# Shift rows split before the turn, a new order of the attention, and rotation straight from PSUM

**Profiler page.** One profiled execution on the slowest core, in us unless ns is written; L12 is line 12 of the kernel. 1 busy time (PEld: TensorE's weight loads), 2 busy tenths in 40 slices (PEclk: granted clock), 3 DMA queues, 4 the chain that ended last, 5 costly groups with the idle time before them and its releaser, 6 DMA issues.

```text
span 103.1 us, 1638 instructions; the slowest of 8 cores (100.3 to 103.1 us)
## 1 busy us (share of the span) xinstructions
PE 85.6 (83%) x552; PEld 44.1 (43%) x552; DVE 74.1 (72%) x196; ACT 39.5 (38%) x86; POOL 49.6 (48%) x97
## 2 busy tenths in 40 slices
PE   5907999888578398979999999898999897999930
PEld 1206985653255063434433353442233524534920
DVE  4747239489999878888997898975202785799991
ACT  5201233100237406756640885876880002083400
POOL 7929993755458700015240455444751059407450
PEclk9995579999999999999999999999999999999999
DMA  2989930000000362663720720600000000000012
GB/s 23 237 236 308 330 130 0 0 0 3 0 6 3 120 172 66 178 178 53 188 50 10 189 35 11 182 27 1 1 0 6 0 0 0 3 0 0 0 44 57
DMA packets 4390, 7.34 MB, mean 71 GB/s; under 512 B 1115, under 2 KB 3035, under 8 KB 4382
## 3 DMA queue, kind: packets, MB, share of 16 engines
q1 hardware_dynamic: 4238, 7.04, 24.9%
q10 hardware_dynamic: 144, 0.20, 1.1%
HBM read 6.15 MB, written 1.05 MB: 70 GB/s over the span
## 4 chain that ended last, share of the span: by engine, by line
PE 39%; DVE 27%; DMA 15%; issue 5%; SPq 4%; POOL 4%; ACT 3%; POOLq 1%; DVEq 0%
PE psum L553 37%; DMA q_st<-neg 6%; DMA xs<-in_x 6%; POOL rstd L367 4%; DMA qD<-parts 3%; DVE zs L1184 3%; DVE stats L857 3%; DVE mix L1170 2%; DVE hs L1010 2%; ACT probs L535 2%; SPq L326 1%; DVE mv L862 1%; SPq L339 1%; DVE rest L1033 1%; DVE mx L1057 1%
## 5 line engine op out<-in xcount | busy, mean ns | idle before, releaser
L1057 DVE TENSOR_REDUCE mx<-psum 128x2 f32<-128x1024 f32 (+3 forms) x32 | 25.1, 821 | 4.6 <-PE psum L553 4.0
L443 POOL TENSOR_SCALAR_AFFINE_SELECT probs<-probs 128x256 f32<-128x256 f32 (+1 forms) x40 | 14.7, 367 | 27.5 <-ACT probs L535 26.3
L535 ACT ACTIVATE probs<-psum 128x512 f32<-128x512 f32 x40 | 21.3, 600 | 12.1 <-PE psum L553 12.0
L553 PE MATMUL psum<-still 128*128 128x512 bf16 x51 | 15.4, 421 | 1.3 <-DVE still L851 1.3
L553 PE MATMUL psum<-q_st,k_st 128*128 128x384 bf16 (+2 forms) x64 | 13.3, 302 | 2.0 <-DMA q_st<-neg 1.1
L367 POOL TENSOR_TENSOR rstd<-ve,half 128x2 f32<-128x2 f32 (+1 forms) x12 | 8.0, 673 | 13.0 <-DVE ve L867 13.0
L553 PE MATMUL psum<-probs,vaug 128*18 128x512 f32 (+3 forms) x128 | 11.0, 437 | 0.0
L553 PEld LDWEIGHTS psum<-q_st,k_st 128*128 128x128 bf16 x64 | 4.9, 97 | 9.6 <-ACT probs L535 2.9
L553 PEld LDWEIGHTS psum<-still 128*128 128x128 bf16 x51 | 5.2, 108 | 7.8 <-issue 3.6
L553 PE MATMUL psum<-k_rows,q_rows 32*128 32x512 bf16 (+3 forms) x64 | 8.5, 302 | 0.0
L553 PE MATMUL psum<-experts_sb,x3T 128*128 128x512 f32 (+1 forms) x24 | 8.5, 489 | 0.0
(11 more groups left out here) (163 smaller groups left out, 144.6 us busy)
## 6 DMA issues: line engine op xcount, KB each, us to landing
q_st<-qD SPq DMA_DIRECT2D x4, 288.0 KB
k_st<-kD SPq DMA_DIRECT2D x12, 96.0 KB
late_sb<-in_late SPq DMA_DIRECT2D x1, 896.0 KB, 11.0
vectors_sb<-in_vectors SPq DMA_DIRECT2D x1, 516.0 KB, 8.4
experts_sb<-in_experts SPq DMA_DIRECT2D x1, 516.0 KB, 3.6
early_sb<-in_early SPq DMA_DIRECT2D x1, 512.0 KB, 7.4
pick<-in_picks SPq DMA_DIRECT2D x1, 512.0 KB, 10.3
kD<-parts SPq DMA_DIRECT2D x3, 128.0 KB
```

The source lines that it names most:

```text
L443: nc.gpsimd.affine_select(diag, diag, pattern=pattern, compare_op=ALU.is_ge, fill=0.0, base=0, channel_multiplier=-1).then_inc(masked, 1)
L535: nc.scalar.activation(probs[g % 2][k][:], bank[n % 3], ACT.Exp, scale=SCALE).then_inc(exp_probs, 1)
L553: return nc.tensor.matmul(dst, lhsT, rhs, start=start, stop=stop, **flags)
L1057: last = nc.vector.tensor_reduce(mx[:, h:h + 2, qt], slot[:, :, lo:lo + (qt + 1) * P], AX_X, ALU.max)
```

**Starting point.**

- time, median of 2: 107.11 us (107.04 to 107.17)
- profiled execution, its own time: 104.83 us
- its span, slowest core (of 100.3 to 103.1): 103.1 us
- busy: PE, DVE, ACT, POOL: 85.6, 74.1, 39.5, 49.6 us
- chain that ended last: PE, DVE, DMA, POOL, ACT: 39%, 27%, 15%, 4%, 3%
- in it: DMA q_st<-neg; DMA xs<-in_x; POOL rstd: 6%; 6%; 4%
- reductions of maxima, L1057, x32: 25.1 us, mean 821 ns
- exponentials of 128x512, ACT L535, x40: 21.3 us busy, mean 600 ns
- inverse roots, POOL L367, x12: 8.0 us, mean 673 ns

**Task.**

```python
mod = (silu(c) @ wmod).reshape(B, 6, 1, -1)      # sa, ca, ga, sb, cb, gb
ga, gb = (2*(g >= 0) - 1) * maximum(abs(g), 0.25)  # for g in (ga, gb)
h = layernorm(x) * (1 + ca) + sa
x = x + ga * linear_attention(h)                 # 16 heads, two key/value projections, layernorm, Wo
h = layernorm(x) * (1 + cb) + sb
# feed-forward block on h:
q = rope(h) @ Wq.T + bq; k = rope(h) @ Wk.T + bk; v = h @ Wv.T + bv   # 16 heads of 8
attn = softmax(causal(q @ k.T / sqrt(8))) @ v
x1 = layernorm(h + attn @ Wout.T + bout, w1, b1)
gates = softmax(x1 @ gate_w.T + gate_b)
moe = sum over the top 2 experts of gate * (x1 @ expert_w.T + expert_b)
x = x + gb * layernorm(x1 + moe, w2, b2)
```

**Patch.**

- Inverse roots: `Ln` and `Exp` on ScalarE in place of an addition on VectorE and a power on GpSimd.
- `x` is laid out by the host with 2 KB for each partition; the key bias and three quarters of `wmod` get transfers of their own, the key bias ahead of `early`.
- Rotation: `h2T` (scale and shift of the turned, normalised x) is no longer its input. VectorE multiplies PSUM by the scale column and by cos or sin in one instruction; the shift's share is added by TensorE from shifted weights, four pairs of products ahead of time.
- Second bf16 parts are made by VectorE from PSUM, not by ScalarE from `rest`; third parts move from VectorE to GpSimd; all `q_rows`, `k_rows` copies are ScalarE's.
- An end's two bf16 parts are made on VectorE in columns, from `mx`, ahead of the turn. One bf16 matmul turns both, ScalarE copies them, one transfer (before: two) sends both rows. The ends take a bank of the scores' rotation, not a slot of the maxima.
- The mask is laid twice side by side, so one product covers both diagonal blocks of a unit; the second gate moves from the rotation into the attention; `PATTERN` and the counts of filling products change.

```diff
-    nc.gpsimd.tensor_tensor(rstd[k][:, tile], ve[k][:, tile], half[:, tile], ALU.pow)
+    nc.scalar.activation(log_var[k][:, lo:hi], mv[k][:, lo:hi, 1], ACT.Ln, bias=eps[:])
+    act.wait_ge(ln_log[k], n)
+    nc.scalar.activation(rstd[k][:, lo:hi], log_var[k][:, lo:hi], ACT.Exp, scale=-0.5)
...
-sp.dma_start(xs[:], x.rearrange("(t p) c -> p t c", p=P))
+sp.dma_start(xs[:], x)
...
+for k in range(2):                     # TensorE, ahead of the turned x
+    for h in range(2):
+        mm(qk_bank[k][h][:, 0:HALF], wqk_shift[:, k], cosT[:, n], stop=False)
+        mm(qk_bank[k][h][:, 0:HALF], wswap_shift[:, k], sinT[:, n], start=False, stop=False)
...
 def rotate(h):                         # VectorE
-    nc.vector.tensor_tensor(hc[:, n], h2T[:, n], cosT[:, n], ALU.mult)
-    nc.vector.tensor_tensor(hs[:, n], h2T[:, n], sinT[:, n], ALU.mult)
+    for dst, turn, ready in ((hc, cosT, hc_ready), (hs, sinT, hs_ready)):
+        nc.vector.scalar_tensor_tensor(dst[:, n], xn2T_bank[h][:, 0:HALF], colmod[:, CB:CB + 1], turn[:, n],
+                                       ALU.mult, ALU.mult)
...
+def second_of(i):                      # VectorE
+    nc.vector.scalar_tensor_tensor(parts[k][:, 1, n], qk_bank[k][i // 2][:, 0:HALF], col(QB + k), parts[k][:, 0, n],
+                                   ALU.add, ALU.subtract)
+def third_part(i):                     # GpSimd, i in RESTS = (0, 2, 3, 1)
+    nc.gpsimd.tensor_tensor(parts[k][:, 2, n], rest[k][:, n], parts[k][:, 1, n], ALU.subtract)
...
-def shift_parts(e):                    # VectorE, after the turn
-    nc.vector.tensor_scalar(neg[e][0:n, 0], src, -1.0, None, ALU.mult)
-    nc.vector.scalar_tensor_tensor(neg[e][0:n, 1], src, -1.0, neg[e][0:n, 0], ALU.mult, ALU.subtract)
+def shift_parts(e, at):                # VectorE, before the turn, src = mx[:, heads]
+    nc.vector.tensor_scalar(turn[e][:, 0:n], src, -1.0, None, ALU.mult)
+    nc.vector.scalar_tensor_tensor(turn[e][:, n:SHIFTS * n], src, -1.0, turn[e][:, 0:n], ALU.mult, ALU.subtract)
+def turn_shifts(e):                    # TensorE
+    mm(dst[0:n, 0:P], turn[e][:, 0:n], ident_bf[:]).then_inc(done, 1)
+def shift_rows(e, src):                # ScalarE
+    return nc.scalar.activation(neg[e][0:n], src[0:n, 0:P], ACT.Copy)
...
-for s in range(SHIFTS):
-    sp.dma_start(q_st[TERMS + s:TERMS + s + 1, ...], neg[e][0:heads * T, s])
+sp.dma_start(q_st[TERMS:ROWS, ...], neg[e][0:SHIFTS * heads * T])
...
-PATTERN = "ffffffffssfzsfzssfzfzssfzsfzssfzfzwfwfwfsssfsfwssfsfsfsssfwfsfsfsssffssswsfswswssscwssswwswswwww"
+PATTERN = "ffffeffyfyfyefyssfzssfzsfzsssfzsfzewfswfsesfssfsswswfesssfswsfssfssfesfsswswswessscwswsswsswswwww"
```

More of the change, by code:

```diff
@@ L35 @@
 TH = T // 2
+LOG_AND_EXP = 6
 EB_ROWS = 64
 PAD_HEADS = 12
+TWO_ONES = 1.0 + 0x3F80 / 2 ** 23
 EB_COLS = NE * C // EB_ROWS
@@ L72 @@
 MAX_UNITS = [[(3, 0)], [(2, 0), (0, 384)], [(1, 0)]]
+DIAGONAL = [(units[0][1] + units[0][0] * P, units[-1][1] + (units[-1][0] + 1) * P) for units in MAX_UNITS]
 PAIRS, UNITS, MAX_SLOTS = H // 2, len(MAX_UNITS), 2
@@ L77 @@
 EXPERTS_AFTER = 4
[L79 to L87, removed]
+ENDED_BY = {((h + n) // 2 - 1, UNITS - 1): e for e, (h, n) in enumerate(ENDS)}
+FILLINGS = [(pair, u) for pair in range(PAIRS) for u in range(UNITS)]
 PLACE = {what: n for n, what in enumerate(FILLINGS)}
 BUILT_AFTER = {(0, 2): 1, (1, 0): 2, (1, 1): 3}
-VALUES_AFTER = (0, 1)
-PATTERN = "ffffffffssfzsfzssfzfzssfzsfzssfzfzwfwfwfsssfsfwssfsfsfsssfwfsfsfsssffssswsfswswssscwssswwswswwww"
+RESTS = (0, 2, 3, 1)
+GATED_AFTER = (2, 2)
+PATTERN = "ffffeffyfyfyefyssfzssfzsfzsssfzsfzewfswfsesfssfsswswfesssfswsfssfssfesfsswswswessscwswsswsswswwww"
 def attention_order():
@@ L103, in attention_order @@
         "c": iter([(0, 0)]),
+        "e": ((e, 0) for e in range(len(ENDS))),
         "z": iter([(0, 0)] * PATTERN.count("z")),
+        "y": iter([(0, 0)] * PATTERN.count("y")),
     }
@@ L109, with build @@
 ORDER = attention_order()
+ROUND = {what: n for n, what in enumerate(what for what in ORDER if what[0] in "se" and what != ("e", 0, 0))}
 SHIFT_OF = {(h // J, h % J // 2 * (BANKS // 2)): e for e, (h, _) in enumerate(ENDS)}
 Q_FIRST, Q_SECOND, K_FIRST, K_SECOND = range(4)
-WARM_START, WARM_FIRST, WARM_SECOND, WARM_TURNED, WARM_CONTEXT, WARM_NORM = 10, 2, 13, 2, 7, 6
-def build(nc, x, first, keys, early, late, experts, eb, vectors, mask, picks, out):
+WARM_START, WARM_FIRST, WARM_TURNED, WARM_SPLIT, WARM_CONTEXT, WARM_NORM = 13, 3, 1, 2, 7, 6
+def build(nc, x, first, keys, key_bias, early, wmod_rest, late, experts, eb, vectors, mask, picks, out):
     ctx = ExitStack()
@@ L156, in col @@
             return cols[:, k:k + 1]
-        half = sb("half", [P, T])
+        eps = sb("eps", [P, 1])
         warm = sb("warm", [P, 1])
@@ L189, in build @@
         mv = [sb(f"mv{k}", [P, T, 2]) for k in range(NORMS)]
-        ve = [sb(f"ve{k}", [P, T]) for k in range(NORMS)]
+        log_var = [sb(f"log_var{k}", [P, T]) for k in range(NORMS)]
         rstd = [sb(f"rstd{k}", [P, T]) for k in range(NORMS)]
@@ L199, in build @@
         mx = sb("mx", [P, H, T])
-        neg = [sb(f"neg{e}", [J * T, SHIFTS, P], BF16) for e in range(len(ENDS))]
+        turn = [sb(f"turn{e}", [P, SHIFTS * J * T], BF16) for e in range(len(ENDS))]
+        neg = [sb(f"neg{e}", [SHIFTS * J * T, P], BF16) for e in range(len(ENDS))]
         probs = [[sb(f"probs{s}_{k}", [P, 512]) for k in range(BANKS)] for s in range(2)]
@@ L373, in _ @@
                     nc.gpsimd.memset(v_columns(k)[..., D:D + 1], 1.0).then_inc(vaug_ones, 1)
[L375 to L378, removed]
+                pair_of_ones = k_st[:].rearrange("p h n -> p (h n)").bitcast(F32)
+                half = H * N // 4
+                for k in range(2):
+                    nc.gpsimd.memset(pair_of_ones[:, k * half:(k + 1) * half], TWO_ONES).then_inc(pads, 1)
                 pool.wait_ge(keys_in, 16)
                 pool.wait_ge(first_in, 16)
+                pool.wait_ge(xn_ready, T)
                 for k in range(0, 4, 2):
@@ L432, in _, with x3_base, x3_shift, out_gains @@
                                         channel_multiplier=0).then_inc(least_set, 1)
+                def third_part(i):
+                    (_, n), k = halves(i // 2), i % 2
+                    pool.wait_ge(part_ready[1][k], i // 2 + 1)
+                    pool.wait_ge(rest_ready[k], i // 2 + 1 if k == 0 else 2)
+                    nc.gpsimd.tensor_tensor(parts[k][:, 2, n], rest[k][:, n], parts[k][:, 1, n], ALU.subtract).then_inc(part_ready[2][k], 1)
+                for i in RESTS:
+                    third_part(i)
+                def x3_base():
+                    pool.wait_ge(rows_ready, 1)
+                    pool.wait_ge(xn2_ready, T)
+                    nc.gpsimd.tensor_tensor(ys[:], xn2[:], rows(cb_row[:]), ALU.mult).then_inc(h2_mul, 1)
+                def x3_shift():
+                    pool.wait_ge(h2_mul, 1)
+                    pool.wait_ge(h2_row_ready, 1)
+                    nc.gpsimd.tensor_tensor(ys[:], ys[:], rows(h2_row[:]), ALU.add).then_inc(ys_ready, 1)
+                def out_gains():
+                    pool.wait_ge(gate_rows_ready, 2)
+                    nc.gpsimd.tensor_tensor(w2g[:], w2B, gate_row[1][:], ALU.mult).then_inc(w2g_ready, 1)
+                    nc.gpsimd.tensor_tensor(b2g[:], b2B, gate_row[1][:], ALU.mult).then_inc(b2g_ready, 1)
+                def out_base():
+                    pool.wait_ge(b2g_ready, 1)
+                    pool.wait_ge(x1_ready, T)
+                    nc.gpsimd.tensor_tensor(xb[:], xs[:], rows(b2g[:]), ALU.add).then_inc(xb_ready, 1)
+                x3_base()
+                x3_shift()
                 for g in range(G):
                     for k, places in enumerate(SCORES):
-                        pool.wait_ge(exp_probs, g * BANKS + k + 1)
+                        if (g, k) == (1, 0):
+                            out_gains()
+                            out_base()
+                        pool.wait_ge(round_read, ROUND[("s", g, k)] + 1)
                         p = probs[g % 2][k]
@@ L487, in _ @@
                 nc.scalar.activation(state_wo[:, 0:C], turned_bank[:, 0:C], ACT.Copy).then_inc(sw_ready, 1)
-                act.wait_ge(colmod_ready, 2)
-                act.wait_ge(xn2T_ps, 2)
-                nc.scalar.activation(h2T[:, HALF:N], xn2T_bank[1][:, 0:HALF], ACT.Identity, bias=colmod[:, SBM:SBM + 1],
+                nc.scalar.activation(q_st[:, PAD_HEADS:H], eps[:].rearrange("p (h n) -> p h n", h=1).to_broadcast([P, H - PAD_HEADS, N]),
+                                     ACT.Copy, scale=0.0).then_inc(pads, 1)
+                for h in range(2):
+                    inverse_root(1, h * TH, (h + 1) * TH, h + 1)
+                act.wait_ge(late_in, 16)
+                act.wait_ge(colmod_ready, 2)
+                nc.scalar.activation(wqk_shift[:], wqkvTs[:, 0:2], ACT.Copy, scale=colmod[:, SBM:SBM + 1]).then_inc(shift_weights, 1)
```

(91 more changed lines are left out.)

258 lines of the change are left out of this document (116 added, 142 removed).

**Outcome.** The edit saved 6.2% of the run time.

The changed kernel took 99.88 us (median of 11, 98.24 to 101.44), the kernel before 105.61 us (median of 10, 105.02 to 107.17); the ratio is 0.938, with a 95% interval of 0.931 to 0.945.

The account below looks back on a forecast made before the run. It took a serial chain of small operations and transfers to bound the kernel up to about 45 us, then TensorE to 79 us. Terms 1.5 + 2.5 + 0.5 + 0.5 = 5 us gave 102.1 us, range 99.6 to 105.0.

Parts of the forecast that it names:

- The opening: Start of the kernel: the x transfer with long rows and the early key bias may bring 0.5 us.
- Rotation and second parts: Up to the first scores: products straight from PSUM take about 1.8 us, second half ready 2.5 us earlier; 2.5 us expected.
- Inverse roots: Norms: roots on ScalarE gain some 0.4 us at each of three on the chain, 0.3 at the last; 1.5 us.
- Third parts and rests ahead of the first reduction: Before the first reduction: VectorE's four rests and GpSimd's third parts cut about 3 us gained at k_rows to 2.5.
- Shift rows in one transfer: At the first scores: two shift transfers (2.80 us on the chain) become one, issued 0.6 us sooner, within the 2.5 us.
- The attention: Attention: TensorE's work hardly shrinks; VectorE loses about 3 us of parts, worth perhaps 0.5 us.
- The rival of the forecast: Attention: same stack transfers, ScalarE's in-order queue delays exponentials and TensorE, about 107.5 us; no chance of its own given.

**Why the prediction was right in its direction and wrong in its size.**

The prediction was 102.1 us, 5 us under the 107.11 then known, with a range down to 99.6; the kernel takes 6.2% less than before, which from 105.6 us is 6.5 us, and comes out just below that range. Its direction was right. That its size came near is in part luck: of its terms two were far too small and one far too large.

The main cause of the gain is that the attention starts 4.0 us sooner (its first reduction of maxima comes 25.8 us after x arrives, in place of 29.8), and most of that is GpSimd's work taken out of VectorE's way: its fills of `k_st` and `q_st`, its weight products, and ys, the base of the third norm's input. The change moves them, though the diff shown does not say so. With nothing but that work moved in the kernel before, the first reduction came 2.9 us sooner. With two memsets of GpSimd put back behind its weight products in the changed kernel, it came at 30.1 us, and the kernel took 105.4 us, a ratio of 0.978 in place of 0.938: some 4 of the 6.5 us were gone. But the sooner start pays only together with the new order of the attention: in the kernel before, with its old order, moving GpSimd's work gave 1.5 us of time.

- **The opening, forecast at 0.5 us from the x transfer and the early key bias: this is the step that failed.** x was there no earlier (first statistics at 4.95 us on the median core before, 5.18 after). But from x to the linear attention's output the kernel now takes 10.75 us in place of 12.89, 2.1 us less. The prediction had no term for VectorE standing behind GpSimd there, and the timeline of the kernel before shows it: an xn pair took 1.41 us in place of 0.59, until two weight products of GpSimd ended, and on two of eight cores a gate step that takes 0.22 us took 1.61 and 1.13, until a memset ended. Nor had it one for the clock: in the kernel before, five of eight cores had a granted clock of 0.50 to 0.72 between 8 and 14 us; after, one had. With only GpSimd's work moved in the kernel before, the opening took 11.71 us, 1.2 less, and two cores had the lower clock; with the old roots in the changed kernel it took 0.65 us more. How much the three more products of zeros at the start give, no run separates, and these are single executions.
- **Rotation and second parts, forecast at 2.5 us at the first scores, by reading PSUM directly.** The four products with cos and sin took 1.66 us in place of 3.80, near the 1.8 forecast. But the second half is ready only 1.2 us sooner after xn, not 2.5, and from xn to the first reduction (rotation and parts) the kernel takes 10.6 us in place of 11.7, only 1.1 less. The saving in the products is real and its cause was named in part (GpSimd beside it, gate steps between), but the new form of the rotation has no share in it: with the rotation put back on h2T in the changed kernel, GpSimd's work still out of the way, the products took 1.43 us and the stretch was 1.05 us shorter. The change gives about 0.9 us away there, because eight shift products keep TensorE until after xn is ready. The prediction counted them as free.
- **Inverse roots, forecast at 1.5 us.** Ln and Exp took 0.30 and 0.20 us, as estimated, but the gain where they stand is 0.65, 0.80, 0.46 and 0.85 us, 2.8 in all (the 0.65 lies in the opening), where the forecast had three times 0.4 and 0.3. With the roots put back alone the kernel took 101.2 us, 2 us more; on the median core the stretch from x to the end is only 1.0 us longer, since 1.2 us or more of what the roots win is lost behind products on TensorE.
- **Third parts and rests ahead of the first reduction, forecast to cost about 0.5 us.** The stretch from the last hs to the first reduction went from 5.98 to 6.13 us, with one hop less in it; what the rests alone cost was not measured.
- **Shift rows in one transfer, counted within the 2.5 us at the first scores.** With two transfers again the ratio was 0.939, the same, and the median core 0.6 us longer. The first scores came 1.8 us earlier (median), later than they might have by choice of the order: two more units of maxima stand ahead of them.
- **The attention, forecast at 0.5 us: 0.7 measured**, as the difference of two larger things. The old order with the new ends costs 3.8 us, and the waits that are new in it are those of TensorE for VectorE's two parts. And the old attention does not pass on an earlier start: with GpSimd's work moved in the kernel before, it took 0.9 us more on the median core, with waits for shift rows. In the kernel after it took 41.8 to 42.1 us on six of eight cores, wherever it began.
- **The rival of the forecast**, ScalarE's queue holding back the exponentials, did not come about: ScalarE's busy time went from 39.5 to 48.7 us, and the exponentials still took 0.60 us each while TensorE's idle time in the two long stretches of the attention fell from 1.3 to 0.4 us.

One loss was in no forecast: between the third norm and the gates the kernel takes 4.19 us in place of 3.84, and on four of eight cores, where the granted clock falls to half between 77 and 82 us, 5.4 to 5.7 us. The first goes with the six products of zeros ahead of x3n, the third norm's output, on which TensorE is still busy when x3n is there; with the old roots put back the stretch is 3.84 again. The cause of the second stays open.

**What to carry to other kernels.**

Before pricing a change, look for instructions that take far longer than their like (0.22 against 1.61 us for 128x128), on every core, and lay the other engines' timeline beside them: what moves the other engine away can be worth more than the change's named parts. Products sized to fill a gap, be they zeros or useful work done ahead, become the path when the gap is shortened; size them again with every step gained. A start that is 3 us earlier is worth only what the next stage lets through (1.5 us with the old attention), so read what that stage waits for.
